# Cross-attention and mixture-of-experts layer: query weights centred in two halves, and another order of work in the first two attention steps

### Which function is being tuned?

```python
def xattn(Q, K, V):                       # Q = layernorm(x), K = V = context; B=32, Sq=100, D=512, 16 heads of 32
    q, k, v = heads(Q @ WQ.T), heads(K @ WK.T), heads(V @ WV.T)
    scores = einsum('bhqd,bhkd->bhqk', q, k) / sqrt(32)
    scores = where(tril(ones(Sq, Skv)), scores, -inf)     # causal: only the first 100 context rows matter
    y = einsum('bhqk,bhkd->bhqd', softmax(scores), v)
    return merge(y) @ Wfc.T + bfc

def ffn(h):                               # 16 experts, F=1024, each takes its top cap = 12 tokens of a sequence
    scores = softmax(h @ gate_w.T).transpose(0, 2, 1)
    topk_w, topk_idx = top_k(scores, cap)
    out = scatter_add(topk_w * ((gelu(x_tok @ Wg.T) * (x_tok @ Wu.T)) @ Wd.T))
    return out + (gelu(h @ Ws_g.T) * (h @ Ws_u.T)) @ Ws_d.T

x = x + xattn(layernorm(x), ctx, ctx)
x = x + ffn(layernorm(x))
```

### Which lines change?

The centring of the query weights, their rounding and their remainder are each done in two halves (two of four blocks of the input dimension each) instead of at once. In step 0 ScalarE takes the first eight heads' exponentials ahead of its three input slices, and GpSimd the first normalisation ahead of the slices' remainders; the scale of the first group's layernorm goes ahead of the second context group's remainders on GpSimd. In step 1 TensorE projects the value tile ahead of the two first transposes. In all other steps the order stays.

```diff
+        def half_q(side, i):
+            return side[:, i * (KC // 2):(i + 1) * (KC // 2), :]
...
# SyncE
-            sp.wait_ge(wq_lo, 1)
+            sp.wait_ge(wq_lo, 2)
             for m in range(GB):
                 load_x(m)
...
# GpSimd
             for m in range(GB):
                 x_lo0(m)
+            rstd1(0)
             for m in range(GB, 2 * GB):
                 ctx_low(m)
-            rstd1(0)
...
                 if tile is not None:
                     add_bias(tile)
+                if n == 0:
+                    normalise(n, 0)
                 for m in ctx_steps(n):
                     ctx_low(m)
                 for m in x_steps(n):
                     x_low(m)
-                if has(n):
+                if has(n) and n:
                     normalise(n, 0)
...
# ScalarE
-            act.wait_ge(wq_centred, 1)
-            copy(w["q"].hi[:, :, :], xin[:, :, :]).then_inc(wq_hi, 1)
+            for i in (0, 1):
+                act.wait_ge(wq_centred, i + 1)
+                copy(half_q(w["q"].hi, i), half_q(xin, i)).then_inc(wq_hi, 1)
...
+                if n == 0:
+                    exponentials(n, 0)
+                    exponentials(n, 1)
                 for m in ctx_steps(n):
                     ctx_high(m)
                 for m in x_steps(n):
                     x_high(m)
                 if turned is not None:
                     scale_x2(turned)
-                if has(n):
+                if has(n) and n:
                     exponentials(n, 0)
                     exponentials(n, 1)
...
# VectorE
-            nc.vector.tensor_tensor(xin[:, :, :], A[:, 0, :].unsqueeze(1).broadcast_to([P, KC, D]), xin[:, :, :],
-                                    ALU.subtract).then_inc(wq_centred, 1)
-            dve.wait_ge(wq_hi, 1)
-            low_part(nc.vector, w["q"].lo[:, :, :], xin[:, :, :], w["q"].hi[:, :, :]).then_inc(wq_lo, 1)
+            for i in (0, 1):
+                nc.vector.tensor_tensor(half_q(xin, i), A[:, 0, :].unsqueeze(1).broadcast_to([P, KC // 2, D]),
+                                        half_q(xin, i), ALU.subtract).then_inc(wq_centred, 1)
+            for i in (0, 1):
+                dve.wait_ge(wq_hi, i + 1)
+                low_part(nc.vector, half_q(w["q"].lo, i), half_q(xin, i), half_q(w["q"].hi, i)).then_inc(wq_lo, 1)
...
# TensorE
-            pe.wait_ge(wq_lo, 1)
+            pe.wait_ge(wq_lo, 2)
             for i in range(KC, 2 * KC):
                 kq(0, i)
...
                 if has(n):
                     scores(n)
+                if n == 1:
+                    values_of(n)
                 if has(n - 1):
                     p_turn(n - 1, 0)
                     p_turn(n - 1, 1)
                 if tile is not None:
                     project(n, tile)
-                elif v_tile(n) is not None:
+                elif v_tile(n) is not None and n != 1:
                     values_of(n)
```

### What does the profiler show before the change?

How to read it: one execution, slowest core, us unless ns; L and a number is a source line. 1 busy time by engine, 2 the same in 40 slices (tenths; PEclk the granted TensorE clock), 3 DMA queues, 4 the chain that set the end, 5 groups by cost and what they waited for, 6 DMA issues and landing times.

```text
span 1730.2 us, 29478 instructions
## 1 busy us (share of the span) xinstructions
PE 1680.1 (97%) x10896; PEld 1534.9 (89%) x10896; DVE 832.9 (48%) x1319; ACT 781.3 (45%) x2064; POOL 453.3 (26%) x516
## 2 busy tenths in 40 slices
PE   7999999998599999999999999999999999999997
PEld 6788888887488999999999999999999999999996
DVE  5567667766443421222355445454555454554541
ACT  4777777766432111111244444444444444444431
POOL 3456545543430320000101112221122222021111
PEclk9999999999799999999999999999999999999999
DMA  6355445444452140124244555554555554555521
GB/s 210 98 146 147 141 128 150 140 138 139 144 173 80 38 93 26 67 73 145 85 146 150 155 158 156 154 158 144 153 151 158 158 154 148 147 153 155 153 43 19
DMA packets 143389, 223.82 MB, mean 129 GB/s; under 512 B 40522, under 2 KB 78398, under 8 KB 143294
## 3 DMA queue, kind: packets, MB, share of 16 engines
q1 hardware_dynamic: 126494, 183.93, 34.1%
q0 software_dynamic: 16800, 38.60, 10.0%
HBM read 170.32 MB, written 45.60 MB: 125 GB/s over the span
## 4 chain that ended last, share of the span: by engine, by line
PE 71%; DVE 1%; ACT 1%; issue 0%; POOL 0%
PE psG L81 8%; PE psG L83 8%; PE psG L82 8%; PE psU L83 8%; PE psU L82 8%; PE psU L81 8%; PE psY L81 8%; PE psY L82 8%; PE psY L83 8%; PE psY L1276 1%; DVE h_lo L88 0%; DVE hg L1461 0%; ACT h_hi L1322 0%; ACT hg L1348 0%; POOL out L1192 0%
## 5 line engine op out<-in xcount | busy, mean ns | idle before, releaser
L1348 ACT ACTIVATE hg<-psG 128x384 f32<-128x384 f32 (+1 forms) x192 | 95.3, 496 | 599.1 <-PE psU L83 599.1
L1461 DVE TENSOR_TENSOR hg<-psU,hg 128x384 f32<-128x384 f32 (+1 forms) x192 | 108.2, 563 | 457.1 <-ACT hg L1348 457.1
L81 PE MATMUL psY<-dn_hi,h_hi 128*128 128x512 f32 x584 | 229.5, 393 | 1.8 <-DVE h_lo L88 1.8
L83 PE MATMUL psY<-dn_hi,h_lo 128*128 128x512 f32 x584 | 230.6, 395 | 0.0
L82 PE MATMUL psY<-dn_lo,h_hi 128*128 128x512 f32 x584 | 230.0, 394 | 0.0
L599 ACT ACTIVATE probs<-probs,peak 100x100 f32<-100x100 f32 x512 | 186.3, 367 | 49.5 <-DVE peak L728 49.4
L1178 POOL DMA_INDIRECT xg<-after_attention_normed,idx_gather x48 | 49.1, 1022 | 548.4 <-PE psY L1276 534.0
L88 DVE TENSOR_TENSOR gu_lo<-gu_raw,gu_hi 128x1024 fp32r<-128x1024 f32 x135 | 165.6, 1227 | 46.8 <-ACT gu_hi L1322 46.8
L88 DVE TENSOR_TENSOR h_lo<-hg,h_hi 128x384 fp32r<-128x384 f32 (+1 forms) x192 | 108.4, 564 | 121.9 <-ACT h_hi L1322 121.9
L1322 ACT ACTIVATE h_hi<-hg 128x384 fp32r<-128x384 f32 (+1 forms) x192 | 101.6, 529 | 128.4 <-DVE hg L1461 128.4
L483 POOL TENSOR_TENSOR probs<-probs,total 100x800 f32<-100x800 f32 x64 | 97.7, 1526 | 174.6 <-DVE total L733 174.6
(11 more groups left out here) (172 smaller groups left out, 3849.8 us busy)
## 6 DMA issues: line engine op xcount, KB each, us to landing
gu_raw<-in_wgu SPq DMA_DIRECT2D x135, 512.0 KB, 4.3
dn_raw<-in_wdn SPq DMA_DIRECT2D x136, 256.0 KB, 3.3
xin<-in_x SPq DMA_DIRECT2D x32, 200.0 KB
xres<-in_x SPq DMA_DIRECT2D x25, 256.0 KB, 3.6
after_attention<-x SPq DMA_DIRECT2D x25, 256.0 KB, 3.0
after_attention_normed<-xn SPq DMA_DIRECT2D x25, 256.0 KB, 2.7
normed_turned_hi<-x2T_hi SPq DMA_DIRECT2D x25, 256.0 KB, 2.7
normed_turned_lo<-x2T_lo SPq DMA_DIRECT2D x25, 256.0 KB, 2.9
```

What stands on the lines that cost most here:

```text
L81: nc.tensor.matmul(out, lhs.hi[li], rhs.hi[ri], start=first, stop=False)
L83: return nc.tensor.matmul(out, lhs.lo[li], rhs.hi[ri], start=False, stop=last)
L1348: nc.scalar.activation(hg[:, f % 2, 0:n], G[f % 2][:, 0:n], ACT.Gelu).then_inc(gelu_done, 1)
L1461: nc.vector.tensor_tensor(hg[:, f % 2, 0:n], U[f % 2][:, 0:n], hg[:, f % 2, 0:n], ALU.mult)\
```

### What were the times without the change?

| | |
|---|---|
| time, median of 3 runs | 1728.83 us (1725.96 to 1729.06) |
| profiled execution, its own time | 1731.73 us |
| span of the profiled execution | 1730.2 us |
| TensorE (PE) busy | 1680.1 us, 97% |
| VectorE (DVE), ScalarE (ACT), GpSimd (POOL) busy | 832.9, 781.3, 453.3 us |

### Faster or slower?

Change in run time: -0.14%.

The changed kernel takes 1725.91 us (median of 20 runs, 1724.45 to 1727.41); the kernel before took 1728.74 us in the runs beside it (1725.96 to 1731.65). The ratio is 0.9986, 95% interval 0.9979 to 0.9992: faster by 2.8 us or 0.14%, where 4.8 us were predicted and a gain of more than 0.2% was held the likeliest (0.65).

A forecast was written before the change was run, and what follows sets the result against it. The prediction took TensorE to bound the kernel nearly everywhere. ScalarE's 4.03 us wait plus about 0.8 us from earlier slices and copies made 4.8 us, without the weights' 1.9 us: 1724.0 us, range 1720.5 to 1728.0.

The forecast's parts named there:

- their chain: Query weights in the opening: halves overlap rounding with other work, shortening centring, rounding and remainder by about 1.9 us.
- the key product of the second step: TensorE, second step: with the value tile ahead of the transposes, this product can start 5 to 7 us earlier.
- Late second-step slices: Danger case: second step's slices land 4 to 5 us later, behind DMA queues and GpSimd's normalisation, eating the gain: 1729 us.
- The shift: Steps behind the second: they are in lockstep, so the earlier start should survive to the end.
- The sum: Whole gain: 4.03 us of ScalarE's wait plus about 0.8 us from earlier slices and copies, 4.8 us.
- slices and copies that run earlier: Term of the total gain beside ScalarE's wait: about 0.8 us.
- the second step's exponentials: ScalarE, second step: still behind their slices, they gain only 0 to 1.5 us.
- ScalarE's wait for the key product: ScalarE, first two steps: its 4.03 us wait for TensorE's product goes, and ScalarE becomes the limit.
- slack: Query weights: the 1.9 us saved mostly serves the second step's gain and isn't added to the total.

### Why the change gained 2.8 us and not 4.8

**The main cause.** The gain comes from two waits of TensorE: the one for the query weights, cut from 2.3 to 0.5 us by the halves, and the ones ahead of the second step's transposes (1.18 and 1.76 us), largely filled by the value tile; with them goes the slow clock that followed such waits in some executions. With these two parts alone the kernel took 1723.06 us, ratio 0.9965 (0.9951 to 0.9978) to the kernel before. The rest of the change, the new order in the first step (GpSimd's layernorm scale ahead of remainders, exponentials and normalisation ahead of the slices), gives part of it back: the full change takes 1725.91 us, ratio 0.9986 (0.9979 to 0.9992), 2.9 us more by the medians; the intervals just don't overlap.

**What was right.** The centring of the weights in halves shortened their chain by about 1.9 us: the wait fell by 1.8 us. The value tile overlapped the waits, the key product of the second step started 5.8 us earlier in the pair of profiled executions (51.22 against 57.03 us; 5 to 7 were forecast), and ScalarE's wait for it went. Late second-step slices were named as the danger, if they came 4 to 5 us later; they were requested 3.7 us later (48.30 against 44.65 us) and cost 1.7 us of waits (1.20 and 0.48 us). The shift then survives: the third step's scores started 4.1 us earlier than in the profiled execution before, the fourth step's too (70.39 against 74.48 us), and the last step's (381.90 against 386.05 us).

**What failed: the early exponentials were counted as a gain.** The sum added about 0.8 us for slices and copies that run earlier, though its own reasoning had copies and next slices come later; the second step's exponentials, behind its slices, were to gain 0 to 1.5 us. They started 0.7 us later (53.08 against 52.38 us), and at 50.39 us with the two good parts alone. The new order in the first step costs about 2.9 us by the medians, and the traces show two reasons.

- The layernorm scale ahead of the second context group's remainders on GpSimd was left out of the sum. The remainders release SyncE's requests of the next slices: requested at 39.40 us in the changed kernel, at 35.29 us with the two good parts alone. Putting only the scale back in the full change gave 1724.55 us, ratio 0.9974 (0.9964 to 0.9983). Keeping it ahead and putting the exponentials and normalisation back gave 1727.86 us, ratio 0.9994 (0.9985 to 1.0003): then the first exponentials wait for the late slices, and TensorE waited 3.71 us for the value copy behind them. The early scale bought nothing in the traces. Before, the first scores started at 38.62 us and their masking at 40.14, 1.5 us later, 0.42 of them a wait for the scale; with the change 36.53 and 38.37 us, 1.8 us later, since a small remainder on VectorE now took 1.03 us instead of 0.23.
- Exponentials and normalisation ahead of the slices put the slices' rounding and remainders off, and so the requests of the second step's slices. With the scale put back these were requested at 47.15 us, against 42.13 us with the two good parts alone, and still waited for 1.62 and 0.42 us, and first to third scores took 22.27 us against 20.89 us with the two good parts alone. By the times alone this part isn't settled, since the intervals (0.9964 to 0.9983, 0.9951 to 0.9978) overlap.

By the medians the early exponentials partly mend what the early scale breaks (1725.91 against 1727.86 us) and cost without it, but in both comparisons the intervals overlap.

**What failed: the price of the wait was taken from one execution.** 4.03 us were counted as ScalarE's wait for the key product. In another execution of the same kernel that wait was 1.41 us, the granted clock in the second step was 1.00 instead of 0.63, the third scores started at 60.35 us instead of 63.54, and the execution took 1727.2 us instead of 1731.73. About 2.6 of the 4.03 us were thus the slow clock that may follow a wait. Against that execution the changed kernel's third scores (59.43 us) gain only 0.9 us, and the kernel with the two good parts (57.07 us) 3.3 us. The runs' own granted clocks, a mean over each run, fit: of 59 runs of the kernel before in the experiments and beside them, the 25 at 0.987 took 1729.9 to 1732.2 us and the 13 at 0.991 took 1725.5 to 1727.2; none of the changed kernel's 20 runs was below 0.989, and they took 1724.5 to 1727.4. So much of the 2.8 us in the medians lies in the dear executions that the shorter waits no longer bring. Where in a run the clock was low only the traces show, so that it was the opening in every dear run is inferred.

**What was luck.** The profiled executions of the two kernels differ by 4.8 us (1731.73 and 1726.95 us), just the sum that was forecast, but 3.2 of the 4.1 us in their third scores lie between two executions of the kernel before. And the median fell near the forecast because errors offset each other: a wait priced too high and a new order that costs against halves whose own gain was left out.

**What failed: the halves aren't slack only.** Their 1.9 us were left out of the sum. With the halves alone the kernel took 1727.49 us, ratio 0.9988 (0.9979 to 0.9997); there TensorE's wait for ScalarE's copy of the key product (1.75 us) and a slow clock behind it (0.81) remained, and the third scores (60.57 us) came no earlier than in the other execution of the kernel before. The value tile alone gave 1726.72 us, 0.9987 (0.9978 to 0.9996). Together they give 0.9965 (0.9951 to 0.9978), a little over the sum of both, within the intervals. In the traces at the full clock, the tile alone brings the third scores from 60.35 to 58.73 us, and the halves with it to 57.07: 1.7 us more, nearly the whole 1.9.

### To carry to other kernels

Work put ahead on one engine puts off what stood there: before moving it, follow what the delayed work releases, here remainders on GpSimd that release the requests of the next inputs, and ask whether the moved result was waited for at all (0.42 us here). Look at more than one execution of the kernel before: a wait that is followed by a slow clock has another price in each, and the profiled time beside the median (1731.73 against 1728.83 us) said that this execution was a dear one. Parts of a change that fill different waits can be timed apart; here two of them together were better than the whole.

### What did the runs show of the hardware?

The TensorE waits of 1 to 2.3 us did not lower the clock in every execution: behind the same 1.76 us wait it was 0.63 of full speed in one and 1.00 in another. Executions of one kernel lay between 1725.5 and 1732.2 us, those with a mean granted clock of 0.987 between 1729.9 and 1732.2 us, those with 0.991 between 1725.5 and 1727.2 us.

VectorE and GpSimd were slower where both subtracted. In the trace before, VectorE's remainders of 1024 columns took 1.22 us while GpSimd was idle and 1.98 and 2.07 us beside its work. Four remainders of 400 columns on GpSimd took 4.05 us where VectorE ran only the centring, which reads one input from PSUM, 5.07 us with the scale behind them and 6.03 us with it ahead. VectorE's remainder of 64 columns took 0.23 us after GpSimd's were done and 1.03 us beside them, as the changed kernel shows:

```profile
33.34 6.03 POOL L88 TENSOR_TENSOR cT_lo<-craw,cT_hi 128x400 fp32r<-128x400 f32 x4
```

```profile
37.41 1.03 DVE L88 TENSOR_TENSOR gate_lo<-gate_raw,gate_hi 128x64 fp32r<-128x64 f32 x1 [0.95 <-ACT gate_hi L533]
```

SBUF — State Buffer in the Trainium skill (Who interferes with whom) says that a VectorE instruction with two SBUF inputs contends with a GpSimd instruction that reads SBUF. The two rows agree: both subtractions read two SBUF tiles, and the small one's 0.8 us more is within the time of one GpSimd remainder, 6.03 / 4 = 1.5 us.
